# Fifth pass of a graph network: four products of 64 columns per block in place of two products of 128 columns and four split ones

## What was changed

In the fifth pass a block is no longer split. ScalarE squares it in place as before, and the four tiles then go to TensorE as whole fp32 products with the 64 columns of unsplit h, tiles 0 and 2 into partitions 0 to 63 of the bank and tiles 1 and 3 into partitions 64 to 127. The copies to `hi` and the differences `lo` fall away in this pass. VectorE writes unsplit h with one more operation in each of 16 row turns of the fourth pass, and the weights of the last product are repeated for the two halves.

```diff
 def final_visits():
     for r in ORDER[5]:
-        out += [Visit(5, r, j, False) for j in range(r, -1, -1)]
+        out += [Visit(5, r, j, False, True) for j in range(r, -1, -1)]
...
-        wide = sb("wide", [P, 4, D])
+        wide = sb("wide", [P, 3, D])
...
+            def half_block(ph, w):
+                v = ph.visit
+                pe.wait_ge(squared, ph.square)
+                for k in range(TB):
+                    half, st = k % 2, h_raw[:, v.j * SPLIT + k, 0, 0, :] if k < SPLIT else h_whole[:, v.j, 2, :, 0]
+                    last = product(ps[half * D:(half + 1) * D, w.bank[ph.bank_name], :], st,
+                                   adj[:, v.q % NA, k, :], k < 2 and bool(ph.opens))
+                last.then_inc(mm, 1)
+
             def whole_block(ph, w):
                 v = ph.visit
                 bank = ps[:, w.bank[ph.bank_name], :]
+                if ph.squared:
+                    half_block(ph, w)
+                    return
                 pe.wait_ge(adj_loaded[v.q % NA], adj_count(v))
...
             def split_block(ph, w):
                 lone = LONE_SQUARE.get(s) if ph.squared else LONE_PLAIN.get(s)
-                if s == 5:
-                    lone = 2
...
                         # PE, turn of a row of pass 5
-                        last = product(out[:, k * D:(k + 1) * D], kept_rows(r)[:, k * P:(k + 1) * P], wide[own, 3, :])
+                        last = product(out[:, k * D:(k + 1) * D], kept_rows(r)[:, k * P:(k + 1) * P], wide[own, 2, :])
...
             # ScalarE
             def prepare(ph):
                 v, slot = ph.visit, ph.visit.q % NA
                 if v.whole:
+                    if ph.squared:
+                        act.wait_ge(adj_loaded[slot], adj_count(v))
+                        nc.scalar.activation(adj[:, slot, :, :], adj[:, slot, :, :], ACT.Square).then_inc(squared, 1)
                     return
...
                     # VectorE, "split" of passes 3 and 4
+                    if s == 4:
+                        nc.vector.tensor_scalar(h_raw[:, tiles(r), 0, 0, :], sums[:, 0:SPLIT, :], 1.0, None, ALU.mult)
                     put(r, {3: 1, 4: 2}[s], sums).then_inc(h_ready[s + 1], 1)
...
-                     np.repeat(w2t, 2, axis=0), np.concatenate([w2t, w2t], axis=0)], axis=1)
+                     np.concatenate([w2t, w2t], axis=0)], axis=1)
```

## What the kernel has to compute

```python
h = relu(layernorm(x)); x = x + adj @ dropout(h, u)
h = relu(layernorm(x)); x = x + relu(concat([h, (adj @ h) / max(adj.sum(1), 1)]) @ W.T)
h = relu(layernorm(x)); x = x + 1.0 - 0.1 * h - 0.01 * sum(h * (adj @ h), axis=1)
h = relu(layernorm(x))
w = adj * adj
for W, b in ((W0, b0), (W1, b1), (W2, b2)):
    h = (w @ h) @ W.T + b
x = x + h
```

## The kernel as it stood

| what | before |
|---|---|
| median of 3 runs | 3188.77 us (3187.76 to 3192.62) |
| profiled execution: its own time | 3193.35 us |
| profiled execution: span | 3191.5 us |
| busy PE / PEld / DVE / ACT / POOL | 99% / 64% / 77% / 65% / 4% |
| read from HBM / written, mean rate | 851.77 MB / 8.39 MB, 270 GB/s |

### Its profile

How to read it: one execution, slowest core, us unless ns; L and a number is a source line. 1 busy time by engine, 2 the same in 40 slices (tenths; PEclk the granted TensorE clock), 3 DMA queues, 4 the chain that set the end, 5 groups by cost and what they waited for, 6 DMA issues and landing times. The chain is left out here.

```text
span 3191.5 us, 32184 instructions
## 1 busy us (share of the span) xinstructions
PE 3149.0 (99%) x11297; PEld 2037.8 (64%) x11297; DVE 2459.5 (77%) x3146; ACT 2061.0 (65%) x1488; POOL 137.1 (4%) x183
## 2 busy tenths in 40 slices
PE   8999999999999999999999999999999999999999
PEld 4666665544466666666666666666666667655555
DVE  8777788888688888888877787888877777755554
ACT  2344432210178887777777777766768888888886
POOL 1000000000000000000011010100000000000000
PEclk9999999999999999999999999999999999999999
DMA  9898998888845555555545555555568899999996
GB/s 357 351 351 338 337 333 326 312 295 304 298 157 202 209 198 207 208 201 208 199 160 185 194 196 191 198 202 198 192 240 312 336 344 346 349 384 377 380 373 260
DMA packets 124079, 862.27 MB, mean 270 GB/s; under 512 B 15437, under 2 KB 15886, under 8 KB 21518
## 3 DMA queue, kind: packets, MB, share of 16 engines
q1 hardware_dynamic: 115200, 838.91, 70.1%
q0 software_dynamic: 6912, 18.88, 1.8%
q10 hardware_dynamic: 1806, 2.43, 0.2%
HBM read 851.77 MB, written 8.39 MB: 270 GB/s over the span
## 5 line engine op out<-in xcount | busy, mean ns | idle before, releaser
L888 DVE TENSOR_TENSOR lo<-adj,hi 128x1536 fp32r<-128x1536 f32 (+2 forms) x986 | 1591.2, 1618 | 539.1 <-ACT hi L767 517.3
L568 PE MATMUL ps<-hi,h 128*128 128x512 f32 (+1 forms) x4340 | 1549.0, 482 | 2.6 <-ACT hi L767 2.5
L767 ACT ACTIVATE hi<-adj 128x1536 fp32r<-128x1536 f32 (+2 forms) x735 | 1005.1, 1369 | 757.8 <-PE ps L568 611.5
L568 PEld LDWEIGHTS ps<-hi,h 128*128 128x128 f32 (+1 forms) x4340 | 820.2, 190 | 592.5 <-issue 460.2
L568 PE MATMUL ps<-adj,h_whole 128*128 128x512 f32 (+1 forms) x2112 | 1087.1, 597 | 1.9 <-DVE h L852 1.3
L760 ACT ACTIVATE adj<-adj 128x2048 f32<-128x2048 f32 x528 | 993.7, 1901 | 12.1 <-DMA adj<-adj_in 10.0
L568 PE MATMUL ps<-lo,h 128*128 128x512 f32 (+1 forms) x2690 | 789.6, 396 | 7.5 <-DVE lo L888 6.7
L568 PEld LDWEIGHTS ps<-lo,h 128*128 128x128 f32 (+1 forms) x2690 | 502.9, 188 | 142.6 <-DVE lo L888 26.3
L568 PEld LDWEIGHTS ps<-adj,h_whole 128*128 128x128 f32 (+1 forms) x2112 | 389.8, 190 | 217.3 <-issue 160.1
L568 PE MATMUL ps<-adj,h_raw 128*128 128x512 f32 x684 | 317.5, 595 | 14.7 <-DVE h L852 14.7
L881 DVE TENSOR_SCALAR hi<-adj 128x1536 fp32r<-128x1536 f32 (+1 forms) x251 | 227.6, 907 | 92.2 <-ACT adj L760 78.5
(11 more groups left out here) (89 smaller groups left out, 895.2 us busy)
## 6 DMA issues: line engine op xcount, KB each, us to landing
adj<-adj_in SPq DMA_DIRECT2D x800, 1024.0 KB, 4.9
x_s<-xb POOLq DMA_DIRECT2D x48, 128.0 KB, 2.6
xb<-x_s POOLq DMA_DIRECT2D x48, 128.0 KB, 3.9
xb<-x_in POOLq DMA_DIRECT2D x32, 128.0 KB, 5.2
u<-u_in ACTq DMA_DIRECT2D x8, 256.0 KB, 7.3
out<-xb POOLq DMA_DIRECT2D x16, 128.0 KB, 2.7
wide<-wide_in ACTq DMA_DIRECT2D x1, 128.0 KB
w<-w_in ACTq DMA_DIRECT2D x1, 64.0 KB
```

The lines of the kernel that those rows point to most:

```text
L568: return nc.tensor.matmul(out, st, moving, start=start, stop=False, skip_group_check=True)
L767: nc.scalar.activation(hi[:, z % NH, 0:ph.tiles, :], adj[:, slot, 0:ph.tiles, :], ACT.Copy).then_inc(hi_act, 1)
L888: nc.vector.tensor_tensor(lo[:, z % NH, 0:ph.tiles, :], adj[:, slot, 0:ph.tiles, :], hi[:, z % NH, 0:ph.tiles, :].bitcast(F32), ALU.subtra ...
```

## Forecast, written ahead of the run

The prediction took TensorE to bound the fifth pass, with the loads just behind and setting the pace after the change. Savings of 13 us from the loads and 11 us at the end, some 24 us, gave 3164 us, range 3148 to 3183.

## On the chip

New time over old: 0.9867, so faster.

| what | after |
|---|---|
| median of 4 runs | 3147.34 us (3146.16 to 3148.82), before in the same comparison 3189.23 us |
| ratio to before | 0.9867, 95% interval 0.985 to 0.9884 |
| profiled execution: its own time | 3146.16 us |
| profiled execution: span | 3144.3 us |
| busy PE / PEld / DVE / ACT / POOL | 97% / 60% / 72% / 64% / 4% |

A forecast was written before the change was run, and what follows sets the result against it.

The forecast's parts named there:

- TensorE bounded the pass, the loads came next: Fifth pass before the change: TensorE sets the pace at 2.65 us per block, DMA engines 96 to 97% busy at 380 GB/s.
- Eight passes in four steps of 0.43 us, 1.72 us per block: TensorE, fifth pass: passes in alternate halves run side by side, about 1.72 us per block; held for likely.
- The loads can do 394 GB/s, 2.66 us per block, which saves 13 us: Fifth-pass loads: 380 GB/s at 0.965 busy means about 394 at full share, 0.10 us less for each of 136 blocks.
- The loads set the pace after the change: Fifth pass after the change: loads bound it at 2.66 us per block, no longer TensorE, nor ScalarE at 1.9 us per square.
- The end saves 11 us: End of the fifth pass: TensorE no longer works off about four blocks after the last load, 4 x 2.65 us.
- The way to slower, both halves sharing one stream, 3296 us: TensorE, fifth pass: passes follow each other, 3.44 us per block, 107 us more; chance of slower by over 0.2%: 0.20.

## Afterwards

### Why the time fell by more than the prediction had it

The main cause: two fp32 products of 64 columns run side by side when one fills partitions 0 to 63 of the bank and the other partitions 64 to 127. A block of the fifth pass so costs TensorE 1.72 us in place of 2.65, the products no longer bound the pass, and it runs at the pace of the loads, 421 GB/s or 2.49 us per block. The time fell from 3189.23 to 3147.34 us. With the same products all put into the lower half a block took 3.43 us and the kernel 3310.93 us, which is 163.6 us more than with both halves and 122 us more than before the change. The prediction had this cause right, and a time of 3164 us; it fell short because it set the rate of the loads too low.

- **TensorE bounded the pass, the loads came next: right.** Before the change TensorE was busy without a gap and the DMA engines moved 382 GB/s between 2850 and 3050 us. After it TensorE is about 83% busy and ScalarE waits 76.3 us for loads where it waited 10.0.
- **Eight passes in four steps of 0.43 us, 1.72 us per block: right.** The trace has block after block at exactly that distance where they lie ready, with the passes of both halves starting 0.01 us apart. The Trainium skill says in "TensorEngine Tiling (Array Packing)", Overview and Tiling Modes, that the array can be run as two independent tiles of 128 x 64; these runs agree, in fp32 too. The halves need not take turns product by product: with two products for one half and then two for the other it was 1.72 us per block again, and 3148.13 us.
- **The loads can do 394 GB/s, 2.66 us per block, which saves 13 us: this step failed.** It took the busy share of the DMA engines (0.965 at 380 GB/s) for the part of their rate in use, and divided. The rate was 421 GB/s, 2.49 us per block, at a share of 1.01: 5% more share went with 11% more bytes. Measured in the two traces, from the first product of the pass to the landing of its last load, 379.1 us became 341.9, a term of 37.2 us in place of 13. Two runs show that the share was at fault, and not that the change lifted a ceiling. With VectorE still making `hi` and `lo` for every block, unread, the loads did 418 GB/s and the kernel took 3150.53 us. And with four buffers in use in place of five the share was 0.96 at 368 GB/s, without any splitting, in a pass that reaches 421. The packet records of the traces tell why the share runs ahead of the rate. Between 2850 and 3050 us half of the loads' packets of 8 KB took 0.31 us or less in both kernels, but the slowest hundredth took over 0.73 us before the change and over 0.32 after it, and the average was 0.329 us before and 0.314 after. The share adds up the packets' times, so a slow packet counts as more busy time and moves no more bytes. The median packet of the trace before already points to the rate: sixteen engines that each move 8192 bytes in 0.309 us come to 424 GB/s, an estimate. Why some packets are slow is not shown.
- **The loads set the pace after the change: right, at 421 GB/s, which is all that they do here.** With the squares left out buffers came free 1.9 us earlier, the loads landed 1.9 us later (10.4 us for 8.5) and the time was 3147.27 us. With half of each block loaded it was 3083.72 us. The Trainium skill, "DMA: Bandwidth & Descriptors", Where 436 GB/s comes from, gives 435 GB/s for the fabric and 425 measured on a load of 16 MB, and says beside it that about 358 bind a load from HBM; this kernel's 421 GB/s stands near the first two and is over the third.
- **The end saves 11 us: wrong, it was 6.2 us.** The step held that TensorE works off about four blocks after the last load, and that the loads, as the slower side, would leave none. From the last landing to the end 23.1 us became 16.9. Before the change three blocks, the rest of a fourth and three row turns lay in that stretch; after it two blocks, two turns and half of a third still do. The last rows have four, three, two and one blocks and each a turn of about 2.1 us on TensorE: two blocks and a turn are 2 x 1.72 + 2.1 = 5.5 us, by estimate more than the 5.0 us in which two loads come, so TensorE falls behind the loads there even at 1.72 us per block.
- **The way to slower, both halves sharing one stream, 3296 us:** it did not happen. The run with one half, which makes it happen, took 3310.93 us.

The two errors pulled apart (24 us too little for the loads, 5 us too much for the end), and the first was the larger.

### What to carry to other kernels

When products have 64 stationary columns, put them into both halves of the bank's partitions, and add the halves in a product that follows anyway: for fp32 products of 512 moving columns four took 1.72 us so, and 3.43 us in one half. Don't scale a rate by the busy share of the DMA engines; look for a stretch of the trace, or make one, in which the loads alone are waited for, and read the rate there. Where short rows end in a turn, count the blocks left at the last landing before the whole end is counted as a gain.

### What was not expected of the hardware

- The DMA engines' busy share does not rise in step with their rate: 0.82 at 293 GB/s, 0.96 at 368, 0.965 at 380, 1.01 at 421, all with loads of 1 MB in this pass.
- Four buffers of 1 MB in place of five cost 52 us (3198.99 us for 3147.34), although the changed kernel at five had the loads full. With four the loads did only 372 to 377 GB/s in stretches at a granted clock of 1.00 (2.4 GHz), so a fallen clock is not the reason. On average 2.5 loads were open in that run (69 x 7.3 / 200), more than the 2.2 of the kernel before at 382 GB/s, so the number of open loads alone does not give the rate either.
- Two products issued for one half and then two for the other ran beside each other as well as four that take turns, 1.72 us per block.
